# A graph and expert layer on one core: factors, routing and scores of one batch interleaved on VectorE

## Chip, cores and metric
One core of a Trainium2 chip. The time is the device time of one execution in microseconds; the metric is the median of several executions.

## What is computed
The input is x (32 graphs of 256 nodes, 128 features) with an adjacency of 0 and 1 for each graph. Two layers, each with a residual:

```
xn = layernorm(x); h = xn @ W.T
e  = leaky(h @ a_left [:, None] + h @ a_right [None, :]), slope 0.2; masked where adj == 0
x  = x + softmax(e) @ h
xn2 = layernorm(x); logits = xn2 @ Wg + bg; the two best of 8 experts, softmax over those two
x  = x + sum over the two of w_e * (gelu(xn2 @ W1[e] + b1[e]) @ W2[e] + b2[e])
```

## The kernel before
The 8192 rows are taken in eight batches (NB = 8) of four graphs (G = 4), eight tiles of 128 rows each (BT = 8). The first stage does attention, second norm and routing for them, and writes each row twice, once for each expert that it goes to, into a table in HBM sorted by expert. The second stage walks over 71 tiles of 256 such rows, runs the expert on them and scatters the results. The last adds them up. The second stage reads the table, so SyncE waits for all scatters of the first stage (L307 to L308) before it loads a tile.

The order of the work is written out by hand for each engine. Three batches are under way at a time: in round i, batch i is at its scores, batch j = i - 1 at its attention output and second norm, batch l = i - 2 at its routing. All engines meet by semaphores. Each engine works through its own list in order, and a wait holds up all that stands behind it on that engine.

VectorE (`batch`, L943 to L1008), in round i: reciprocal of the sums of the exponentials (L950, waits for all eight exponentials of batch j); residuals of graphs 0 and 1 (L855); masks of batch i (L825) and right scores with their row maxima (L833, two tiles for a graph); the other masks; four statistics (L883) for the first norm of batch i + 2; the logits' bias (lg, L885) and the first choice of an expert with four more statistics between its steps (L780); the second choice; residuals 2 and 3; sum of picks (L898, L899); right scores 2 and 3; destinations (L904 to L910); row maxima to `nsum` and `negm` (L842, L843); the pack of batch l (`rows`, L918 to L920); statistics of the second norm (L791); leaky on the scores (L849); aggregates (L800) and factors (L806 to L814, thirteen small dependent steps, the last being `shift`) of both norms at once; four tiles of the second norm (L862). VectorE doesn't order an operation behind the one before it by itself where one reads what the other wrote: each such pair goes by a semaphore that VectorE waits on (`Own`, L762).

ScalarE (`batch`, L488 to L529): copies of projected rows, first norm of batch i + 1 (L412), high halves of the weights (L476), high rows of the pack (L470), scaled weights (L484); then it waits for `negm` and adds the left score to eight tiles (L434), copies the pack for the second expert (L462, waits for L920), and makes the exponentials with their sums (L441), each graph behind its leaky step, with copies of transposed probabilities between (L423); then half of the second norm (L455).

TensorE: transposes of the probabilities (L619), attention (L628), transposes of the second norm (L637), projections (L603, L610), routing logits (L644), ranks (L653 to L656).

GpSimd (L381 to L386): for each batch, eight scatters for the first expert (L369, wait for L920), two subtractions for the low halves of the weights (L378), eight scatters for the second expert (wait for L462). There are two packs, used in turn. ScalarE writes a pack again only when its scatters of two batches ago have landed (L467).

SyncE loads x and the adjacency of the next batches as their buffers come free.

Of the kernel before, what the change touches and what calls it, by code (L numbers as in the profile page):

```python
# [27 lines left out]
EPS = 1e-5  # L28
SLOPE = 0.2
# [6 lines left out]
def graph_moe(nc, x, adj, W, a, Wg, bg, W1, b1, W2, b2, out):  # L36
    B, N, D = x.shape
    E, _, H = W1.shape
    TOK = B * N
    TT = TOK // P  # L40
    GT = N // P
    G = 4
    BT = G * GT
    Q = G // 2
    NB = B // G
# [26 lines left out]
    with ExitStack() as ctx:  # L72
# [680 lines left out]
        def _(dve):  # L753
# [8 lines left out]
            class Own:  # L762
# [7 lines left out]
                def __call__(self, ins):  # L770
                    self.n += 1
                    ins.then_inc(self.sem, 1)
                    dve.wait_ge(self.sem, self.start + self.n)

                def beside(self, ins, b, t):

                    self.n += 1
                    ins.then_inc(self.sem, 1)
                    if b is not None:
                        dve.bn_stats(stats[:, 0, t, :], X[:, bass.ds(b * BT + t, 1), :])  # L780
                    dve.wait_ge(self.sem, self.start + self.n)
# [7 lines left out]
            def statistics(which, b):  # L789
                for t in range(BT):  # L790
                    last = dve.bn_stats(stats[:, which, t, :], X[:, bass.ds(b * BT + t, 1), :])  # L791
                return last
# [25 lines left out]
            def mask(i, j, g):  # L818

                if g == 0:  # L820
                    dve.wait_ge(s_adj, i * 16 + 16)
                if j is not None:
                    dve.wait_ge(s_pt, j * G + (g + 1))
                at = slice(g * GT, (g + 1) * GT)
                dve.tensor_scalar(S[:, at, :], adj_sb[:, at, :], 0.0, MASKED, ALU.is_equal, ALU.mult  # L825
                                  ).then_inc(s_mask, 1)

            def right_scores(i, g):
# [5 lines left out]
                                                    ALU.add, ALU.max, rmax[:, t:t + 1])  # L834
                last.then_inc(s_s, 1)

            def row_maxima(i):

                left = h_sb[:, :, :, D].rearrange("p g t -> p (g t)")
                dve.wait_ge(s_s, i * G + G)  # L840
                dve.wait_ge(s_h, i * G + G)
                att(dve.scalar_tensor_tensor(nsum[:, :], rmax[:, :], -1.0, left, ALU.mult, ALU.subtract))  # L842
                dve.scalar_tensor_tensor(negm[:, :], nsum[:, :], SLOPE, nsum[:, :], ALU.mult, ALU.min  # L843
                                         ).then_inc(s_negm, 1)
# [6 lines left out]
            def residual(j, g):  # L851
                dve.wait_ge(s_av, j * G + (g + 1))
                for t in range(g * GT, (g + 1) * GT):
                    xt = X[:, bass.ds(j * BT + t, 1), :].rearrange("p o d -> p (o d)")
                    last = dve.scalar_tensor_tensor(xt, AR[g % 2][:, (t % GT) * P:(t % GT + 1) * P],  # L855
                                                    rsum[:, t:t + 1], xt, ALU.mult, ALU.add)
                last.then_inc(s_x1, 1)
# [12 lines left out]
            def choose(oh, m, f, b, t):  # L870

                rout.beside(dve.tensor_reduce(m[:, :], lg[:, :, :], AX, ALU.max), b, t)
                rout.beside(dve.tensor_tensor(tmp[:, :, :], lg[:, :, :], over_e(m), ALU.is_equal), b, t + 1)
                rout.beside(dve.tensor_tensor(tmp[:, :, :], tmp[:, :, :], ramp[:, :, :], ALU.mult), b, t + 2)
                rout.beside(dve.tensor_reduce(f[:, :], tmp[:, :, :], AX, ALU.max), b, t + 3)
                rout(dve.tensor_tensor(oh[:, :, :], ramp[:, :, :], over_e(f), ALU.is_equal))

            def first_choice(l, b=None):
                if b is not None:
                    dve.wait_ge(s_x, b * 16 + 16)  # L880
                    dve.sem_inc(s_vturn, 1)
                    for t in range(4):
                        dve.bn_stats(stats[:, 0, t, :], X[:, bass.ds(b * BT + t, 1), :])  # L883
                dve.wait_ge(s_lg, l + 1)
                rout(dve.tensor_tensor(lg[:, :, :], LOGITS.rearrange("p (t e) -> p t e", e=E),  # L885
                                       bg_rep[:, :].rearrange("p (o e) -> p o e", o=1).broadcast_to([P, BT, E]),
                                       ALU.add))
                choose(oh1, m1, f1, b, 4)

            def second_choice(l):  # L890
                rout(dve.scalar_tensor_tensor(lg[:, :, :], oh1[:, :, :], REJECT, lg[:, :, :], ALU.mult, ALU.add))
                choose(oh2, m2, f2, None, 0)
                dve.tensor_tensor(picks[:, :, :], oh1[:, :, :], oh2[:, :, :], ALU.add).then_inc(s_picks, 1)
                dve.tensor_tensor(gap[:, bass.ds(l * BT, BT)], m2[:, :], m1[:, :], ALU.subtract)

# [47 lines left out]
            def batch(i, j, l, more, weights=False, shared=True):  # L943


                if l is not None:
                    rout.begin(l * ROUT)
                if j is not None:
                    dve.wait_ge(s_p, j * G + G)
                    att(dve.reciprocal(rsum[:, :], psum_p[:, :]))  # L950
                    residual(j, 0)
                    residual(j, 1)
                if i is not None:
                    for g in range(G if l is None else 2):
# [12 lines left out]
                    right_scores(i, 1)  # L967
                    if l is not None:
                        mask(i, j, 2)
                        mask(i, j, 3)  # L970
                    if weights:
                        maximum(1, w2f, s_w2).then_inc(s_amax, 1)
                if l is not None:
                    first_choice(l, i + 2 if more else None)
                    second_choice(l)
                if j is not None:
                    residual(j, 2)
                    residual(j, 3)
                if l is not None:
                    picks_total(l)  # L980
                if i is not None:
                    right_scores(i, 2)
                    right_scores(i, 3)
                if l is not None:
                    destinations(l)
                if i is not None:
                    row_maxima(i)
                if more and l is None:
                    dve.wait_ge(s_x, i * 16 + 48)
                    dve.sem_inc(s_vturn, 1)  # L990
                    last = statistics(0, i + 2)
                if l is not None:
                    rows(l)
                if j is not None:
                    dve.wait_ge(s_x1, j * G + G)
                    dve.sem_inc(s_vturn, 1)
                    last = statistics(1, j)
                if i is not None:
                    for g in range(G):
                        leaky(i, g)  # L1000
                if weights:
                    scales()
                if more:
                    dve.wait_ge(s_xn, i * Q + 2 * Q)
                if more or j is not None:
                    factors(([0] if more else []) + ([1] if j is not None else []), last)
                if j is not None:
                    second_norm(j, shared)  # L1008


            norm.begin(0)
            dve.wait_ge(s_x, 16)
            factors([0], statistics(0, 0))
# [16 lines left out]
            batch(1, 0, None, True)  # L1030
            for i in range(2, NB - 2):
                norm.begin(i * NORM + 2 * NORM), att.begin(i * ATT - 1)
                batch(i, i - 1, i - 2, True)
                norm.end(), att.end(), rout.end()
            for i in (NB - 2, NB - 1):
                norm.begin(NB * NORM + (i + 2 - NB) * NORM), att.begin(i * ATT - 1)
                batch(i, i - 1, i - 2, False, shared=i < NB - 1)
            norm.begin(NB * NORM + 2 * NORM), att.begin(NB * ATT - 1)
            batch(None, NB - 1, NB - 2, False, shared=False)
            rout.begin((NB - 1) * ROUT)  # L1040
# [106 lines left out]
```

## Time and profile before
| what | value |
|---|---|
| median of 3 runs | 540.3 us (539.95 to 541.15) |
| profiled execution, its own time | 540.64 us |
| its span from first to last instruction | 538.9 us |
| busy: PE, DVE, ACT, POOL | 62%, 81%, 58%, 59% of the span |
| mean granted TensorE clock | 0.807 of full |
| chain that ended last | POOL 51%, issue 29%, DVE 5%, DMA 5% |
| of it, scatters of packed rows (L369) | 25% |
| of it, scatters of the experts' outputs (L392) | 22% |

The chain is followed back from the last instruction, at each step to what released it or to the instruction ahead of it on its engine. "issue" is time in which an engine waited for nothing that the profile shows; on POOL it is mostly the pause between two scatters. The first stage fills the span up to about 275 us, the second up to about 493.

### The profile page before, as it was taken

What the parts mean: (1) busy time and instruction counts of PE and PEld (TensorE: products, weight loads), DVE (VectorE), ACT (ScalarE), POOL (GpSimd) and SP (SyncE); (2) the same over time, 40 slices, a digit from 0 to 9 for tenths busy, and PEclk for the clock granted to TensorE, in tenths of its full rate; (3) what the DMA queues carried; (4) which work ended last, traced back from release to release, by engine and by line L of the source; (5) the groups of instructions that cost most, each with busy time, mean ns of one, the idle gap of its engine ahead of it and who ended that gap; (6) DMA issues with size and microseconds to landing.
All of it is one profiled execution on the core that took longest, in us unless ns stands there. A gap on an engine that the chain in (4) does not pass through costs nothing.

```text
span 538.9 us, 12316 instructions
## 1 busy us (share of the span) xinstructions
PE 334.7 (62%) x3465; PEld 306.5 (57%) x3465; DVE 436.1 (81%) x1304; ACT 312.4 (58%) x713; POOL 317.3 (59%) x302
## 2 busy tenths in 40 slices
PE   1646839393939485230029999999999999910000
PEld 1535739392938474230018999999999999910000
DVE  5988999989998889868009999998999999910897
ACT  3478888788888958311017767776776777600000
POOL 2000128787878788886723777777777777774000
PEclk9768797788879787755559999999999999975555
DMA  8963041424223111111425655554454443112996
GB/s 264 320 154 119 0 123 42 157 58 143 89 75 114 50 44 47 44 44 49 127 50 72 109 100 106 109 105 98 94 92 96 95 84 75 51 42 78 334 345 181
DMA packets 115313, 58.98 MB, mean 109 GB/s; under 512 B 63995, under 2 KB 108960, under 8 KB 115252
## 3 DMA queue, kind: packets, MB, share of 16 engines
q1 hardware_dynamic: 97872, 36.63, 28.8%
q0 software_dynamic: 8640, 16.87, 10.5%
q10 hardware_dynamic: 8740, 4.72, 2.9%
q8 instruction: 32, 0.52, 0.4%
q14 instruction: 29, 0.24, 0.2%
HBM read 25.85 MB, written 23.94 MB: 92 GB/s over the span
## 4 chain that ended last, share of the span: by engine, by line
POOL 51%; issue 29%; DVE 5%; DMA 5%; SPq 3%; PE 2%; ACT 2%; DVEq 1%; POOLq 1%; ACTq 0%
POOL expert_rows L369 25%; POOL expert_out L392 22%; DVE X L1116 4%; DMA X<-in_x_dram 3%; SPq L290 2%; POOL w1l L378 2%; POOL w2l L378 2%; DMA wf<-expert_out 1%; DVEq L1116 1%; POOLq L392 1%; PE bank L619 1%; ACT xn L412 1%; PE bank L628 1%; SPq L286 1%; SPq L284 1%
## 5 line engine op out<-in xcount | busy, mean ns | idle before, releaser
L392 POOL DMA_INDIRECT expert_out<-y_sb,tag x142 | 158.0, 1113 | 60.9 <-issue 42.7
L562 ACT ACTIVATE S<-bank,b1T,inv 128x256 f32<-128x256 f32 x284 | 137.4, 564 | 82.4 <-PE bank L723 82.2
L737 PE MATMUL bank<-w2h,adj_sb 128*128 x568 | 100.2, 219 | 1.3 <-DVE hl L1087 1.2
L738 PE MATMUL bank<-w2l,adj_sb 128*128 x568 | 99.8, 219 | 0.0
L739 PE MATMUL bank<-w2h,hl 128*128 x568 | 99.8, 219 | 0.0
L721 PE MATMUL bank<-xT,w1h 128*128 128x256 f16 x284 | 78.4, 276 | 31.9 <-DMA xT<-expert_rows 31.9
L1087 DVE SCALAR_TENSOR_TENSOR hl<-S,scale,adj_sb 128x1024 f16<-128x1024 f32 x71 | 91.2, 1284 | 2.5
L1085 DVE TENSOR_SCALAR adj_sb<-S,scale 128x1024 f16<-128x1024 f32 x71 | 61.9, 872 | 35.2 <-ACT S L562 32.5
L369 POOL DMA_INDIRECT expert_rows<-pack_even,target_even x64 | 68.7, 1074 | 36.3 <-issue 18.3
L369 POOL DMA_INDIRECT expert_rows<-pack_odd,target_odd x64 | 68.4, 1069 | 23.0 <-issue 20.0
L723 PE MATMUL bank<-xT,w1l 128*128 128x256 f16 x284 | 78.3, 276 | 0.0
L722 PE MATMUL bank<-xT,w1h 128*128 128x256 f16 x284 | 78.3, 276 | 0.0
L619 PE MATMUL bank<-ident,S 128*128 128x128 f32 x128 | 28.8, 378 | 58.2 <-ACT S L441 58.2
L737 PEld LDWEIGHTS bank<-w2h,adj_sb 128*128 128x128 f16 x568 | 55.5, 98 | 3.6 <-issue 2.6
L619 PEld LDWEIGHTS bank<-ident,S 128*128 128x128 f32 x128 | 21.4, 196 | 62.5 <-ACT S L441 62.5
L1116 DVE SCALAR_TENSOR_TENSOR X<-wf,wts,X 128x128 f32 x128 | 35.3, 347 | 26.1 <-DMA wf<-expert_out 23.1
L738 PEld LDWEIGHTS bank<-w2l,adj_sb 128*128 128x128 f16 x568 | 55.5, 98 | 1.5 <-issue 0.2
L739 PEld LDWEIGHTS bank<-w2h,hl 128*128 128x128 f16 x568 | 55.5, 98 | 0.0
L721 PEld LDWEIGHTS bank<-xT,w1h 128*128 x284 | 28.1, 99 | 34.7 <-issue 32.0
L628 PE MATMUL bank<-h_sb,pT 128*128 128x128 f32 x256 | 46.1, 347 | 0.6 <-DVE rmax L833 0.6
L628 PEld LDWEIGHTS bank<-h_sb,pT 128*128 128x128 f32 x256 | 42.8, 257 | 1.8 <-issue 1.0
L1096 DVE SCALAR_TENSOR_TENSOR y_sb<-bank,inv,b_rep 128x256 f32<-128x256 f32 x71 | 33.9, 478 | 1.8 <-PE bank L739 1.2
(147 smaller groups left out, 678.0 us busy)
## 6 DMA issues: line engine op xcount, KB each, us to landing
adj_sb<-in_adj_dram SPq DMA_DIRECT2D x8, 1024.0 KB
wf<-expert_out SPq DMA_DIRECT2D x32, 256.0 KB, 5.8
X<-in_x_dram SPq DMA_DIRECT2D x8, 512.0 KB, 7.8
out_dram<-X ACTq DMA_DIRECT2D x16, 256.0 KB, 5.8
expert_out<-y_sb,tag POOLq DMA_INDIRECT x142
wf<-in_L_ffn_W_dram SPq DMA_DIRECT2D x1, 2048.0 KB, 12.8
xT<-expert_rows SPq DMA_TRANSPOSE x71
tag<-expert_rows SPq DMA_DIRECT2D x71, 1.0 KB
```

The lines of the kernel that those rows point to most:

```text
L369: pool.indirect_dma_start(rows_d[:, :], bass.IndirectOffsetOnAxis(ap=targets[b % 2][:, c, t:t + 1], axis=0), packs[b % 2][:, c, t, :], Non ...
L392: pool.indirect_dma_start(y_d[:, :], bass.IndirectOffsetOnAxis(ap=tag[:, s % TS, half, :].bitcast(U32), axis=0), y_sb[:, s % YR, half * P: ...
L562: ins = act.activation(hid[:, k, c * T:(c + 1) * T], Z[k][c // 2][:, (c % 2) * T:(c % 2 + 1) * T], ACT.Gelu, bias=b1T[:, bass.ds(e * C + c ...
L628: last = pe.matmul(AR[g % 2][:, t * P:(t + 1) * P], pT[:, g, n * N + t * P:n * N + (t + 1) * P], h_sb[:, g, n, 0:D], start=(n == 0), stop= ...
L721: pe.matmul(z, hi, xT[:, s % XS, 0:T], start=True, stop=False)
L722: pe.matmul(z, hi, xT[:, s % XS, T:2 * T], start=False, stop=False)
L723: last = pe.matmul(z, lo, xT[:, s % XS, 0:T], start=False, stop=True)
L737: pe.matmul(y, hh[:, u % 4, at], hi, start=(c == 0), stop=False)
L738: pe.matmul(y, hh[:, u % 4, at], lo, start=False, stop=False)
L739: last = pe.matmul(y, hl[:, u % 4, at], hi, start=False, stop=(c == C - 1))
L1087: dve.scalar_tensor_tensor(hl[:, k, :], hid[:, s % 2, :], scale[:, 2:3], hh[:, k, :], ALU.mult, ALU.subtract).then_inc(s_split, 1)
L1116: last = dve.scalar_tensor_tensor(xt, yf[:, k, c, t, :], wts[:, c, bass.ds(q * FT + t, 1)], xt, ALU.mult, ALU.add)
```

## The change
Rounds 2 to 7 use a new function `middle` on VectorE; rounds 0, 1 and the one after the last batch keep `batch`. Nothing changes on other engines. `put` starts an operation that signals its end, without waiting; `wait` waits for all such operations of its kind. So operations of other kinds stand between a step and the wait for it. The four statistics ahead of the logits' bias move between the steps of the second choice.

```
 def put(self, ins):
+    self.n += 1
+    ins.then_inc(self.sem, 1)
+def wait(self):
+    dve.wait_ge(self.sem, self.start + self.n)
...
 def first_choice(l, b=None):
     if b is not None:
         dve.wait_ge(s_x, b * 16 + 16)
         dve.sem_inc(s_vturn, 1)
-        for t in range(4):
-            dve.bn_stats(stats[:, 0, t, :], X[:, bass.ds(b * BT + t, 1), :])
...
-def second_choice(l):
+def second_choice(l, b=None):
...
-    choose(oh2, m2, f2, None, 0)
+    choose(oh2, m2, f2, b, 0)
...
+def middle(i, j, l, more, shared):
+    rout.begin(l * ROUT)
+    dve.wait_ge(s_p, j * G + G)
+    att(dve.reciprocal(rsum[:, :], psum_p[:, :]))
+    residual(j, 0)
+    residual(j, 1)
+    mask(i, j, 0)
+    mask(i, j, 1)
+    right_scores(i, 0)
+    right_scores(i, 1)
+    mask(i, j, 2)
+    mask(i, j, 3)
+    first_choice(l, i + 2 if more else None)
+    second_choice(l, i + 2 if more else None)
+    residual(j, 2)
+    dve.wait_ge(s_picks, l + 1)
+    rout.put(dve.tensor_reduce(picks_sum[:, :], picks[:, :, :].rearrange("p t e -> p e t"), AX, ALU.add))
+    residual(j, 3)
+    rout.wait()
+    rout.put(dve.tensor_tensor(picks_before[:, :], picks_before[:, :], picks_sum[:, :], ALU.add))
...
+    dve.wait_ge(s_x1, j * G + G)
+    dve.sem_inc(s_vturn, 1)
+    norm.put(statistics(1, j))
+    right_score(i, 4)
+    norm.wait()
+    if more:
+        dve.wait_ge(s_xn, i * Q + 2 * Q)
+        dve.sem_inc(s_vturn, 1)
+    for w in which:
+        for t in range(BT):
+            last = dve.bn_aggr(mv[:, w, t, :], stats[:, w, t, :])
+    norm.put(last)
+    right_score(i, 5)
+    norm.wait()
...
```

`right_score(i, t)` is one tile of `right_scores`, with the waits of its graph ahead of the first of two. What follows, in pairs of a factor step and what stands beside it before the next wait:

| step of the factors | beside it |
|---|---|
| variance scaled (as L806) | right score 6 |
| shift right (as L807) | right score 7 |
| subtract from the constant (as L808) | copy of the picks before (as L904), slots (as L905) |
| Newton 1, first product | nsum (as L842) |
| Newton 1, second product | both products of one-hot and slot (as L907, L908) |
| Newton 1, end | negm (as L843), which releases ScalarE's additions |
| Newton 2, first product | both target reductions (as L909, L910) |
| Newton 2, second product | the pack, `rows` (L918 to L920), which releases GpSimd |
| Newton 2, end | leaky of graph 0 |
| Newton 3, first product | leaky of graph 1 |
| Newton 3, second product | leaky of graph 2 |
| Newton 3, end | leaky of graph 3 |
| shift (as L814) | nothing; then the release of both norms and `second_norm` |

```
-                batch(i, i - 1, i - 2, True)
+                middle(i, i - 1, i - 2, True, True)
...
-                batch(i, i - 1, i - 2, False, shared=i < NB - 1)
+                middle(i, i - 1, i - 2, False, i < NB - 1)
```

## Rows read from the trace of the kernel before

**Rows 1.** Timeline of POOL (start us, us, what, idle before it with releaser):
```profile
103.30 0.96 POOL L369 DMA_INDIRECT expert_rows<-pack_odd,target_odd  x1 [1.47 <-DVE target_odd L920]
104.57 3.23 POOL L369 DMA_INDIRECT expert_rows<-pack_odd,target_odd  x1 [0.30 <-issue]
...
115.52 1.16 POOL L378 TENSOR_TENSOR w1l<-wf,w1h 128x512 f16<-128x512 f32 x1
...
205.41 0.95 POOL L369 DMA_INDIRECT expert_rows<-pack_odd,target_odd  x1 [0.31 <-issue]
...
272.46 0.95 POOL L369 DMA_INDIRECT expert_rows<-pack_odd,target_odd  x1 [0.30 <-issue]
```

**Rows 2.** Timeline of DVE: starts of L920, which releases a pack:
```profile
76.86 0.17 DVE L920 CAST target_even<-target_f 128x16 uint32<-128x16 f32 x1
...
102.86 0.17 DVE L920 CAST target_odd<-target_f 128x16 uint32<-128x16 f32 x1
...
204.26 0.17 DVE L920 CAST target_odd<-target_f 128x16 uint32<-128x16 f32 x1
```

**Rows 3.** Timeline of DVE: marks of two turns of the loop:
```profile
67.27 0.21 DVE L885 TENSOR_TENSOR lg<-bank,bg_rep 128x64 f32<-128x64 f32 x1
...
93.16 0.20 DVE L885 TENSOR_TENSOR lg<-bank,bg_rep 128x64 f32<-128x64 f32 x1
...
101.56 0.17 DVE L843 SCALAR_TENSOR_TENSOR negm<-nsum 128x8 f32<-128x8 f32 x1
...
112.11 0.20 DVE L950 RECIPROCAL rsum<-psum_p 128x8 f32<-128x8 f32 x1
...
116.67 1.75 DVE L825 TENSOR_SCALAR S<-adj_sb 128x512 f32<-128x512 int32 x2
...
119.12 0.20 DVE L885 TENSOR_TENSOR lg<-bank,bg_rep 128x64 f32<-128x64 f32 x1
```

**Rows 4.** Timeline of ACT behind the negm of 101.56:
```profile
101.77 3.30 ACT L434 ACTIVATE S<-S,h_sb 128x256 f32<-128x256 f32 x8 [0.21 <-DVE negm L843]
...
111.05 0.19 ACT L441 ACTIVATION_READ_ACCUMULATOR S<-S,negm 128x1 f32 x1
```

**Rows 5.** Timeline of PE: routing of two batches:
```profile
65.22 1.92 PE L644 MATMUL bank<-wg,xn2T 128*128 128x8 f32 x16
...
116.32 2.08 PE L644 MATMUL bank<-wg,xn2T 128*128 128x8 f32 x16
```

**Rows 6.** Timeline of DVE: steps of the two choices:
```profile
93.40 0.22 DVE L872 TENSOR_REDUCE m<-lg 128x8 f32<-128x64 f32 x1
93.53 0.29 DVE L780 BATCH_NORM_STATS2 stats<-X 128x6 f32<-128x128 f32 x1
93.73 0.21 DVE L873 TENSOR_TENSOR tmp<-lg,m 128x64 f32<-128x64 f32 x1
...
95.21 0.22 DVE L872 TENSOR_REDUCE m<-lg 128x8 f32<-128x64 f32 x1
95.47 0.22 DVE L873 TENSOR_TENSOR tmp<-lg,m 128x64 f32<-128x64 f32 x1
```

**Rows 7.** Timeline of DVE: what the change moves around negm:
```profile
97.75 0.26 DVE L898 TENSOR_REDUCE picks_sum<-picks 128x8 f32<-128x64 bf16 x1
...
98.43 0.42 DVE L833 CUSTOM_DVE_ANT_0 S<-S,bank 128x256 f32<-128x256 f32 x1 [0.22 <-DVE picks_before L899]
...
99.45 0.42 DVE L833 CUSTOM_DVE_ANT_0 S<-S,bank 128x256 f32<-128x256 f32 x1 [0.26 <-issue]
...
100.14 0.40 DVE L904 CAST picks_before<-picks_before 128x8 bf16<-128x8 f32 x1
...
102.94 1.63 DVE L791 BATCH_NORM_STATS2 stats<-X 128x6 f32<-128x128 f32 x8
...
106.89 1.16 DVE L800 BATCH_NORM_AGGREGATE mv<-stats 128x2 f32<-128x6 f32 x16
...
111.08 1.11 DVE L862 TENSOR_SCALAR xn<-X,mv,rstd 128x128 f32<-128x128 f32 x4 [0.25 <-DVE shift L814]
```

More of the change, by code:

```diff
@@ L773, in __call__, with put @@
                     dve.wait_ge(self.sem, self.start + self.n)
+                def put(self, ins):
+                    self.n += 1
+                    ins.then_inc(self.sem, 1)
+                def wait(self):
+                    dve.wait_ge(self.sem, self.start + self.n)
                 def beside(self, ins, b, t):
@@ L835, in right_scores, with right_score @@
                 last.then_inc(s_s, 1)
+            def right_score(i, t):
+                g = t // GT
+                if t % GT == 0:
+                    dve.wait_ge(s_mask, i * G + (g + 1))
+                    dve.wait_ge(s_hr, i * G + (g + 1))
+                    dve.sem_inc(s_vturn, 1)
+                done_ = dve.tensor_tensor_reduce(S[:, t, :], S[:, t, :], AR[g % 2][:, N:2 * N], 1.0, -3e38,
+                                                 ALU.add, ALU.max, rmax[:, t:t + 1])
+                if t % GT == GT - 1:
+                    done_.then_inc(s_s, 1)
             def row_maxima(i):
@@ L974, in batch @@
                     first_choice(l, i + 2 if more else None)
-                    second_choice(l)
+                    second_choice(l, i + 2 if more else None)
                 if j is not None:
@@ L1008, in batch, with newton_r, newton_n @@
                     second_norm(j, shared)
+            def middle(i, j, l, more, shared):
[11 more added lines that the diff above has]
+                first_choice(l, i + 2 if more else None)
+                second_choice(l, i + 2 if more else None)
+                residual(j, 2)
[4 more added lines that the diff above has]
+                rout.put(dve.tensor_tensor(picks_before[:, :], picks_before[:, :], picks_sum[:, :], ALU.add))
+                which = ([0] if more else []) + [1]
+                at = slice(which[0], 2)
+                var, r, n = mv[:, at, :, 1], rstd[:, at, :], newton[:, at, :]
+                dve.wait_ge(s_x1, j * G + G)
[5 more added lines that the diff above has]
+                    dve.wait_ge(s_xn, i * Q + 2 * Q)
+                    dve.sem_inc(s_vturn, 1)
+                for w in which:
[4 more added lines that the diff above has]
+                norm.wait()
+                norm.put(dve.tensor_scalar(var, var, EPS, float(1 << 26), ALU.add, ALU.mult))
+                right_score(i, 6)
+                norm.wait()
+                norm.put(dve.tensor_scalar(r.bitcast(I32), var.bitcast(I32), 1, None, ALU.logical_shift_right))
+                right_score(i, 7)
+                norm.wait()
+                norm.put(dve.tensor_scalar(r.bitcast(I32), r.bitcast(I32), -1.0, float(0x5F3759DF),
+                                           ALU.mult, ALU.add))
+                dve.wait_ge(s_rank, l + 1)
+                rout.wait()
+                dve.tensor_copy(picks_before16[:, :], picks_before[:, :])
+                rout.put(dve.tensor_tensor(slot[:, :, :], RANK.rearrange("p (t e) -> p t e", e=E), region[:, :, :],
+                                           ALU.add))
+                norm.wait()
+                def newton_r(grown):
+                    norm.put(dve.scalar_tensor_tensor(r, n, 3.0 * grown * grown, r, ALU.subtract, ALU.mult,
+                                                      reverse0=True))
+                def newton_n(first):
+                    norm.put(dve.tensor_tensor(n, r if first else n, var if first else r, ALU.mult))
+                left = h_sb[:, :, :, D].rearrange("p g t -> p (g t)")
+                newton_n(True)
+                dve.wait_ge(s_s, i * G + G)
+                dve.wait_ge(s_h, i * G + G)
+                att.put(dve.scalar_tensor_tensor(nsum[:, :], rmax[:, :], -1.0, left, ALU.mult, ALU.subtract))
+                norm.wait()
+                newton_n(False)
+                rout.wait()
+                dve.tensor_tensor(oh1[:, :, :], oh1[:, :, :], slot[:, :, :], ALU.mult)
+                rout.put(dve.tensor_tensor(oh2[:, :, :], oh2[:, :, :], slot[:, :, :], ALU.mult))
+                norm.wait()
+                newton_r(1.0)
+                att.wait()
+                dve.scalar_tensor_tensor(negm[:, :], nsum[:, :], SLOPE, nsum[:, :], ALU.mult, ALU.min
+                                         ).then_inc(s_negm, 1)
+                norm.wait()
+                newton_n(True)
+                rout.wait()
+                dve.tensor_reduce(target_f[:, 0, :], oh1[:, :, :], AX, ALU.add)
+                rout.put(dve.tensor_reduce(target_f[:, 1, :], oh2[:, :, :], AX, ALU.add))
+                norm.wait()
+                newton_n(False)
+                rout.wait()
+                rows(l)
+                norm.wait()
+                newton_r(2.0)
+                leaky(i, 0)
+                norm.wait()
+                newton_n(True)
+                leaky(i, 1)
+                norm.wait()
+                newton_n(False)
+                leaky(i, 2)
+                norm.wait()
+                newton_r(16.0)
+                leaky(i, 3)
+                norm.wait()
+                norm(dve.scalar_tensor_tensor(shift[:, at, :], mv[:, at, :, 0], -1.0, r, ALU.mult, ALU.mult))
+                for w in which:
+                    dve.sem_inc((s_rstd, s_rstd2)[w], 1)
+                second_norm(j, shared)
```

## Prediction
> **What bounds the kernel now.** I read the chain that ended last first: it runs through the scatters of GpSimd (POOL), first those of the packed rows, later those of the experts' outputs. So I opened POOL's timeline. Its last scatter of packed rows starts at 272.46, and stage two (the experts) hangs on that landing [rows 1]. A pack here is the pair of buffers that one batch of rows is written to, released by L920. A batch costs POOL sixteen scatters of 1.27 us from start to start, two low-weight subtractions of 2.24 us together, and a stall of about 2.3 us in one scatter (3.23 us against 0.95 of the others): 24.4 us. From the second to the fourth pack it waits for each one: 1.48 us idle before 103.30, of which 0.30 is its usual gap [rows 1]. From the scatter at 205.41, the first of pack 5 (counted from 0), no scatter waits for a pack any more. So the time of the kernel follows the moment at which pack 5 is there: 67.05 us of POOL's own work lie between 205.41 and 272.46, and nothing else of the first stage reaches stage two.
>
> The packs come at 76.86, 102.86, ..., 204.26 [rows 2], five intervals of 25.48 us on average (the first three 26.0 to 25.85, the last two about 24.8). What makes an interval? VectorE (DVE) has nearly no idle time there, which looks like a DVE bound. But there is a loop around it through two other engines, and its slack is the question. I follow one turn, from the logits' bias (L885) on: lg starts at 93.16, negm (L843) at 101.56, that is **8.40 us of DVE** [rows 3]. ScalarE (ACT) answers 0.21 later with eight additions (3.30 us), copies the pack, then makes eight exponentials with their sums, the last read at 111.05 for 0.19 [rows 4]: end 111.24, which is **9.68 us** after negm. In all six batches this piece is 9.67 or 9.68. DVE takes those sums up in the reciprocal at 112.11 [rows 3], so the loop has only 0.87 us of slack at this place. From there PE turns, projects and routes; the last routing matmul ends at 116.32 + 2.08 = 118.40 [rows 5], 7.16 after the exponentials (the other four turns: 6.2 to 6.9, mean of five 6.64). The masks of the same stretch end at 118.34: the pair takes 1.75 us where it takes about 0.75 where POOL is quiet, since POOL's subtractions run at 115.52 [rows 1, 3]. Then come four statistics and lg at 119.12. One turn: 8.40 + 9.68 + 7.88 = 25.96.
>
> **The change, part by part.** All of it is on DVE; no DMA, no semaphore of another engine and no step of POOL's, ACT's or PE's order changes. What moves is when each release comes. The new order puts between lg and negm what before came after the pack: the second norm's statistics, the aggregates and six steps of the factors. It puts the pack, the leaky steps and the last Newton steps behind negm.
>
> Prices. Two dependent small operations start 0.26 apart (95.21, 95.47 [rows 6]); with a statistic between them 0.33 (93.40, 93.53, 93.73) [rows 6]. So a statistic in such a gap adds about 0.07. A factor step of 16 columns occupies 0.08 where the next one doesn't depend on it (102.86 to 102.94 for L920 and what follows [rows 2, 7]), against 0.21 to 0.23 in the chain: the thirteen steps from the end of the aggregates (106.89 + 1.16) to 111.08 take 3.0 us [rows 7].
>
> Between lg and negm, for a batch with a next one to prepare:
> - today 8.40;
> - four statistics between the steps of the second choice: +0.30;
> - the sum of picks goes under the residuals: 97.75 to 98.43 was 0.68 [rows 7], about 0.22 is left: -0.46;
> - statistics of the second norm, eight at 0.19: +1.56 (102.94, 1.63 [rows 7]); the wait for the residuals ahead of them is now exposed. The trace has no such wait; its nearest rows are the idle 0.22 and 0.25 behind a completion with semaphore instructions (98.43, 111.08 [rows 7]). Bounds 0 and 0.4; I take 0.25;
> - aggregates 1.16 [rows 7] with a wait ahead, 1.26;
> - two steps beside right scores: +0.15. The idle 0.26 before 99.45 [rows 7], between the last two pairs of right scores, goes (PE is now long done), and some of it stays as waits beside factor steps: -0.18, between -0.26 and +0.15;
> - from the cast at 100.14 [rows 7] to negm was 1.42. Out go the two target reductions, in come four more steps that hide beside slots and products: 0.92, so -0.50.
>
> Sum: 8.40 + 0.30 - 0.46 + 1.56 + 0.25 + 1.26 + 0.15 - 0.18 - 0.50 = **10.78 us**. For batches 6 and 7, without statistics for a later batch (eight at 0.07) and with half the aggregates (-0.58): 9.60.
>
> Negm to the end of the exponentials stays 9.68: leaky steps now start about 2.0 us after negm and end by 4.8, and ACT wants the first only behind its additions, 3.5 us after negm, and the pack copy of about 1 us. The pack is released 1.8 us after negm (before 1.3), in time for that copy.
>
> Exponentials to lg: the four statistics ahead of lg are gone (-0.78), and DVE starts when the sums are there, 0.87 earlier than now. But PE's routing isn't there before 6.64 on average, and the masks still meet POOL's subtractions. With no collision 6.64; with today's, where the masks end, 7.1. Between them: 6.9. Where the masks wait for a full 2.24 us pair it would be up to 8.2; that is the upper end.
>
> The new turn: 10.78 + 9.68 + 6.9 = 27.36, and 26.18 for batches 6 and 7. Five intervals: 3 x 27.36 + 2 x 26.18 = 134.4, against 127.4 today: **+7.0 us**. So DVE, though it works less, is late for negm, and then stands idle before the reciprocal: it is through with everything about 6.1 us after negm and waits until 9.7.
>
> First pack: routing ended at 65.22 + 1.92 = 67.14 [rows 5], so lg can't start earlier than now (67.27 [rows 3]) although its four statistics are gone. It stands 10.78 + 1.81 after lg instead of 9.6: **+2.9 us**; if routing were ready sooner than its modelled end, 2.1.
>
> Pack 5 comes 9.9 later, at 214.2. POOL, which came 1.15 after it, then waits for it and starts 0.44 after it as at 102.86 and 103.30 [rows 1, 2]: 214.6 against 205.41, **+9.2 us**. The leaky steps, now apart from each other, may stall POOL for 0.5 to 2.5 us instead of its 1.6 in this batch; I take no difference. Packs 6 and 7 follow at some 21 us, under POOL's 24 and 22.6, so they stay hidden. In the batches before, POOL's stall is covered by its new wait of about 3 us. The profiled execution took 540.64, 0.34 over the median 540.3; 540.64 + 9.2 = 549.8, and against the median **549.5 us**.
>
> **A rule of the skill.** The rows above show that an independent DVE operation starts 0.13 us after one that lasts 0.22 [rows 6]. The Trainium skill, in VectorE: DVE Perf Modes, "The DRAIN you can't avoid", says that the next operation doesn't start before the pipeline is empty, and its rules for authors advise counting operations, not semaphores. By it the interleaving would hide nothing, and the sum would be that of the second rival below.
>
> **Rivals.**
> First, the loop doesn't bind, and the change is **not slower**. The place is the reciprocal: if its sums were there when DVE comes, a turn would fall under POOL's own 24.4 and POOL would lose its three waits, 3 x 1.18 = 3.5 us, against +2.9 or +2.1 for the first pack: 540.64 - 0.6 to - 1.4, some 539 to 540. It decides at a turn of 25.5 us, the present mean. For it: DVE saves some 2.5 us per batch (thirteen steps at 0.13 and the choice). Against it: 9.68 can't shrink, routing has never come under 6.2, and lg to negm would have to be below 9.6 in every batch.
> Second, small operations don't overlap with their partners. Then each of nine steps before negm costs 0.13 more, 1.2 per turn, six times: 549.5 + 7 = 556.5. The pairs in the choice speak against it; that right scores write an accumulator is the one thing the trace doesn't show beside a factor step.
> Third, POOL's subtractions meet the masks or the choice later and fuller than now, 0.6 to 1.3 us more per turn: 552.5 to 556. The masks start 12.7 us after the pack, the subtractions 11.1 to 13.1, depending on the stall; for it, that they are this close.
> Fourth, the turn is at its low end (6.64, no exposed wait): 2.5 to 4 us less, 545.5 to 547.
>
> **Chances.** Forecast with its small errors (547 to 552.5) 0.60; low end 0.15; collision 0.12; no overlap 0.06; not slower 0.07. The range 545 to 553.5 holds the forecast, the low end and part of the collision. A measurement of this kernel tells from no change about 0.2%, 1.1 us. Not slower splits into faster 0.04 and same 0.03; slower 0.93.
>
> **What would show it.** Right: idle time of DVE before the reciprocal L950 released by ACT's exponentials, 3 to 4 us in each of five batches; L920 starts 27.4 apart, then 26.2, the first near 79.8; negm 10.8 after lg; POOL waiting about 3 us before each of packs 1 to 5, and its last scatter near 281.7. Wrong: no idle time before L950, or packs under 25.5 apart. A pair of right score and factor step longer than 0.45 speaks for the second rival; masks of over 2 us for the third.

## The result: 547.8 us, slower by 1.3%
The changed kernel takes 547.84 us (median of 4 runs, 546.86 to 548.25) against 540.72 (4 runs); the ratio is 1.013 with an interval of 1.011 to 1.015. The profiled execution took 546.86, with a span of 545.1.

The waits of VectorE in the changed kernel, over the stretch of rounds 2 to 7 (line waited for, us in total, times, longest):

```profile
DVE rsum L1031 <- ACT S L441: 17.6, 5, 3.6
DVE X L873 <- PE bank L628: 4.5, 5, 1.1
```

Line 1031 is the new reciprocal. Before, VectorE never waited there [rows 3]; now it idles 3.5 us in each of five rounds, for the exponentials. Then it waits up to 1.1 us more for TensorE's attention output. One turn of the loop on VectorE (start, us, what):

```profile
66.06 0.23 DVE L901 TENSOR_TENSOR lg<-bank,bg_rep 128x64 f32<-128x64 f32 x1 [0.59 <-PE bank L644]
...
73.23 1.16 DVE L1062 BATCH_NORM_AGGREGATE mv<-stats 128x2 f32<-128x6 f32 x16
74.31 0.39 DVE L850 CUSTOM_DVE_ANT_0 S<-S,bank 128x256 f32<-128x256 f32 x1
...
74.62 0.17 DVE L1066 TENSOR_SCALAR mv<-mv 128x16 f32<-128x16 f32 x1
74.70 0.41 DVE L850 CUSTOM_DVE_ANT_0 S<-S,bank 128x256 f32<-128x256 f32 x1
...
76.31 0.17 DVE L1082 SCALAR_TENSOR_TENSOR rstd<-newton,rstd 128x16 f32<-128x16 f32 x1
76.39 0.16 DVE L1101 SCALAR_TENSOR_TENSOR negm<-nsum 128x8 f32<-128x8 f32 x1
...
78.19 0.17 DVE L936 CAST target_even<-target_f 128x16 uint32<-128x16 f32 x1
...
81.47 1.11 DVE L880 TENSOR_SCALAR xn<-X,mv,rstd 128x128 f32<-128x128 f32 x4 [0.27 <-DVE shift L1125]
86.09 0.20 DVE L1031 RECIPROCAL rsum<-psum_p 128x8 f32<-128x8 f32 x1 [3.50 <-ACT S L441]
...
93.03 0.23 DVE L901 TENSOR_TENSOR lg<-bank,bg_rep 128x64 f32<-128x64 f32 x1 [0.53 <-PE bank L644]
```

Read it against [rows 3]. The logits' bias (lg) comes at 66.06, negm (L1101) at 76.39: 10.33 us, against 8.40. The aggregates (73.23) and the first factor steps (74.62) now stand ahead of negm. Each hides well: from step L1066 at 74.62 the right score starts 0.08 later. The pack is released at 78.19, 12.13 after lg, against 9.70. From negm to the last exponential it is again 9.67, so the reciprocal runs at 86.09, although VectorE was through at 82.6. The next lg comes at 93.03, an interval of 26.97, against 25.9.

POOL in the changed kernel:

```profile
78.68 1.53 POOL L369 DMA_INDIRECT expert_rows<-pack_even,target_even  x1 [19.13 <-DVE target_even L936]
80.52 1.45 POOL L369 DMA_INDIRECT expert_rows<-pack_even,target_even  x1 [0.30 <-issue]
...
105.60 1.23 POOL L369 DMA_INDIRECT expert_rows<-pack_odd,target_odd  x1 [3.66 <-DVE target_odd L936]
107.14 1.07 POOL L369 DMA_INDIRECT expert_rows<-pack_odd,target_odd  x1 [0.30 <-issue]
...
133.28 1.23 POOL L369 DMA_INDIRECT expert_rows<-pack_even,target_even  x1 [5.16 <-DVE target_even L936]
...
213.82 1.23 POOL L369 DMA_INDIRECT expert_rows<-pack_odd,target_odd  x1 [4.04 <-DVE target_odd L936]
...
279.65 0.95 POOL L369 DMA_INDIRECT expert_rows<-pack_odd,target_odd  x1 [0.30 <-issue]
```

It waits 3.4 to 5.0 us beyond its usual 0.30 before each of packs 1 to 5, where before it waited 1.2 or nothing [rows 1]. The first scatters of a pack take 1.53 and 1.45, or 1.23 and 1.07, us, where one took 3.23 before [rows 1]. Without a stall a scatter takes 0.96. The last scatter of rows starts at 279.65 against 272.46.

The turns of all kernels (the experiments e1 to e10 are told below), worked out from the starts in their timelines, in us. The first three columns of numbers are means over the turns of packs 0 to 4. Then come the start of the first pack, the time from pack 0 to pack 5, and the start of POOL's last scatter of rows:

| kernel | lg to negm | negm to end of exponentials | end to next lg | first pack | packs 0 to 5 | last scatter |
|---|---|---|---|---|---|---|
| before | 8.3 | 9.67 | 7.5 | 76.86 | 127.40 | 272.46 |
| changed | 10.1 | 9.66 | 7.5 | 78.19 | 135.19 | 279.65 |
| e1_negm_first | 7.5 | 12.7 | 7.2 | 82.27 | 135.71 | 285.11 |
| e2_wait_at_once | 12.1 | 9.67 | 6.8 | 82.98 | 141.88 | 292.23 |
| e3_stats_early | 9.4 | 9.67 | 7.2 | 77.75 | 131.08 | 275.54 |
| e4_both_first | 7.9 | 10.3 | 6.3 | 77.35 | 121.04 | 266.12 |
| e5_small_parts | 8.8 | 9.76 | 7.0 | 76.70 | 126.94 | 272.65 |
| e6_copy_late | 10.1 | 8.72 | 7.1 | 79.14 | 128.58 | 274.76 |
| e7_before_copy_late | 8.9 | 8.98 | 8.2 | 76.83 | 131.87 | 276.85 |
| e8_all | 8.1 | 8.96 | 7.5 | 77.50 | 122.25 | 266.81 |
| e9_fill | 8.0 | 8.71 | 7.0 | 77.94 | 118.09 | 263.46 |
| e10_before_fill | 8.7 | 8.72 | 7.7 | 78.30 | 125.38 | 271.84 |

How the difference adds up between the two profiled executions: the first pack 1.33 later, five intervals 7.79 longer, so pack 5 is 9.12 later. POOL came 1.15 behind that pack before and now follows 0.44 behind it: 8.41. Its last three batches take 65.83 us instead of 67.05: 7.19. What follows takes 265.45 instead of 266.44: 6.2, which is 545.1 - 538.9.

Two executions, of e4 at 540.21 and of e7 at 547.68, ran over 1.5% above the fastest of their kernel; the ratios below leave them out, the medians keep them.

### The profile page after: what moved, and what is told of

It is laid out like the page before. It is cut to its first block, busy times and chain, and to the rows that moved or that the text cites. A ratio compares the mean times of both kernels' runs of the same rounds, so it can differ in the third digit from the quotient of the medians.

```text
span 545.1 us, 12320 instructions
## 1 busy us (share of the span) xinstructions
PE 333.6 (61%) x3465; PEld 304.8 (56%) x3465; DVE 425.8 (78%) x1304; ACT 312.5 (57%) x713; POOL 306.2 (56%) x302
## 4 chain that ended last, share of the span: by engine, by line
POOL 48%; issue 32%; DVE 5%; PE 4%; ACT 2%; DMA 2%; DVEq 1%; POOLq 1%; SPq 0%; ACTq 0%
POOL expert_rows L369 23%; POOL expert_out L392 22%; DVE X L1235 4%; POOL w1l L378 2%; POOL w2l L378 2%; DVEq L1235 1%; POOLq L392 1%; ACT S L434 1%; PE bank L619 1%; ACT xn L412 1%; DMA wf<-expert_out 1%; PE bank L610 1%; PE bank L721 1%; DMA xT<-expert_rows 0%; PE bank L628 0%
## 5 line engine op out<-in xcount | busy, mean ns | idle before, releaser
L369 POOL DMA_INDIRECT expert_rows<-pack_even,target_even x64 | 63.6, 994 | 46.1 <-DVE target_even L936 28.0
L369 POOL DMA_INDIRECT expert_rows<-pack_odd,target_odd x64 | 62.6, 978 | 32.7 <-issue 19.7
L628 PE MATMUL bank<-h_sb,pT 128*128 128x128 f32 x256 | 43.3, 330 | 0.7 <-DVE rmax L840 0.7
L628 PEld LDWEIGHTS bank<-h_sb,pT 128*128 128x128 f32 x256 | 40.3, 243 | 1.9 <-issue 1.1
```

The source lines that it names most:

```text
L369: pool.indirect_dma_start(rows_d[:, :], bass.IndirectOffsetOnAxis(ap=targets[b % 2][:, c, t:t + 1], axis=0), packs[b % 2][:, c, t, :], Non ...
L628: last = pe.matmul(AR[g % 2][:, t * P:(t + 1) * P], pT[:, g, n * N + t * P:n * N + (t + 1) * P], h_sb[:, g, n, 0:D], start=(n == 0), stop= ...
```

## The experiments
All ratios below are against the kernel before, measured beside each on the same chip: 541.26 us with e1 to e4, 540.90 with e5 to e8, 541.30 with e9 and e10.

**e1_negm_first: negm early, pack late.** In `middle`:
```
 rout.put(... picks_before ...)
+right_scores(i, 2)
+right_scores(i, 3)
+row_maxima(i)
...
-norm.put(statistics(1, j))
-right_score(i, 4)
-norm.wait()
+norm(statistics(1, j))
...
-att.put(... nsum ...)
...
-dve.scalar_tensor_tensor(negm ...)
```
The other right scores leave their places beside factor steps in the same way.

> Edit to the changed kernel: right scores 2 and 3 and the row maxima (nsum, negm) go ahead of the second norm's statistics; everything else, the late pack too, stays. Loop theory (an interval is lg to negm, negm to the end of the exponentials, exponentials to lg): negm comes 7.4 us after lg instead of 10.3, but ScalarE is busy with scaled weights until about 8.7 after lg, so an interval falls from 27.0 to 27.8 to about 25.4, the pack stays some 12 us after lg, and the time is 539 (537 to 542). Rival, the interleaving itself (its waits and pairs) costs the time: 547 to 549. Rival, the late pack costs it, whatever negm does: 546 to 549.

Measured 551.26 us, ratio 1.019 (1.015 to 1.022). My loop theory missed by 12 us, and the second rival was nearer. ScalarE's timeline shows why (start, us, what, idle before it with releaser):

```profile
76.72 3.28 ACT L434 ACTIVATE S<-S,h_sb 128x256 f32<-128x256 f32 x8
82.48 1.06 ACT L462 ACTIVATE pack_even<-pack_even 128x1024 f32<-128x1024 f32 x1 [2.48 <-DVE target_even L936]
83.44 0.49 ACT L441 ACTIVATE S<-S,negm 128x256 f32<-128x256 f32 x1
```

Negm did come 7.6 us after lg. But between ScalarE's additions and its exponentials stands the copy of the pack (L462), and that waited 2.48 us for the late pack. From negm to the last exponential it became 12.8 us. So the loop has two gates on VectorE, negm and the pack, and I had only watched one. In the change itself the pack is in time (1.8 us after negm, with the copy due 3.4 after).

**e2_wait_at_once: the order of the change without overlap.** In `Own.put`:
```
 ins.then_inc(self.sem, 1)
+dve.wait_ge(self.sem, self.start + self.n)
```

> Edit to the changed kernel: the same order, but VectorE waits for each step before it starts the one beside it. Loop theory with overlap: some ten steps ahead of negm cost 0.13 us more each, so lg to negm grows by about 1.3, each of five intervals by as much and the first pack by 1.3 to 1.8: 554 to 557. What is lost behind negm costs nothing, since VectorE idles 3.5 us before the reciprocal; that idle time shrinks. Rival, an operation starts only when the pipeline is empty, so nothing was hidden: 547 to 549. Rival, the idle time of VectorE absorbs all of it: 547 to 549.

Measured 558.28 us, ratio 1.031 (1.028 to 1.034). Lg to negm is 12.4 us in the first turns, 2.0 more than in the change, where I expected 1.3. The places that I had not counted are the right scores and statistics, which now wait as well:

```profile
77.83 0.17 DVE L1067 TENSOR_SCALAR mv<-mv 128x16 f32<-128x16 f32 x1
78.22 0.42 DVE L851 CUSTOM_DVE_ANT_0 S<-S,bank 128x256 f32<-128x256 f32 x1 [0.22 <-DVE mv L1067]
...
79.86 0.17 DVE L1093 SCALAR_TENSOR_TENSOR nsum<-rmax,h_sb 128x8 f32<-128x8 f32 x1
80.07 0.18 DVE L1087 TENSOR_TENSOR newton<-newton,rstd 128x16 f32<-128x16 f32 x1
```

The right score behind step L1067 (77.83) starts 0.39 later instead of 0.08; nsum and the Newton step behind it were 0.11 apart and are 0.21 apart. So the interleaving hides about 2 us ahead of negm, and is worth some 10 us of time in this order (ratios 1.031 and 1.013). It isn't what makes the change slow.

**e3_stats_early: same work as before, one block earlier.** In `batch` of the kernel before:
```
     picks_total(l)
+early = i is not None and l is not None
+if early:
+    dve.wait_ge(s_x1, j * G + G)
+    dve.sem_inc(s_vturn, 1)
+    last = statistics(1, j)
 if i is not None:
     right_scores(i, 2)
...
-if j is not None:
+if j is not None and not early:
     dve.wait_ge(s_x1, j * G + G)
```

> Edit to the kernel before: in rounds 2 to 7 the eight statistics of the second norm go from behind the pack to ahead of right scores 2 and 3. No instruction is added or taken away. Loop theory: lg to negm 8.4 + 1.7, of which the loop's slack of 0.87 takes some; an interval grows by 0.8 to 1.5, the first pack by 1.7, idle time of about 1 us appears before the reciprocal: 545 to 549. Rival, VectorE's amount of work bounds it, so that only the first pack is late and partly hidden: 541 to 542.

Measured 544.07 us, ratio 1.0057 (1.0034 to 1.008): slower by 2.8 us with not one instruction more. The way from pack 0 to pack 5 is 3.7 us longer (131.1 against 127.4), and that is what an amount-of-work bound can't give. The time lies just under my range, since lg to negm grew by some 1.1 where I expected 1.7: 0.5 us of the statistics fell into gaps between right scores. The reciprocal, never idle before, now idles 0.29 to 0.93 us for the exponentials in four rounds.

**e4_both_first: negm and the pack ahead of all norm work.** In `middle`, behind the sum of picks:
```
+right_scores(i, 2)
+right_scores(i, 3)
+(copy of picks before, slots; nsum; products; negm; target reductions; rows(l))
+norm.put(statistics(1, j)), leaky(i, 0), norm.wait()
+(aggregates, put), leaky(i, 1), norm.wait()
+(L806, put), leaky(i, 2), norm.wait()
+(L807, put), leaky(i, 3), norm.wait()
+(the ten remaining factor steps, each waited for at once)
```

> Edit to the changed kernel: after the picks come right scores 2 and 3, row maxima beside the destinations, then the pack; the second norm's statistics, aggregates and factor steps come last, beside the leaky steps where there is one. Loop theory: negm some 7.5 us after lg, ScalarE free at 8.7, an interval of about 25.3, the first pack about 9 us after lg: 537 (535 to 539), under the kernel before. Rival, the order around negm does not matter: 547. Rival, VectorE's work bounds the interval at 25.9 as it seemed before: 540 to 541.

Measured 535.91 us, ratio 0.988 (0.984 to 0.992), though single runs spread from 531.6 to 540.2. The time is in my range, but the interval behind it was mis-sized: 24.2 us from pack to pack, where I expected 25.3. It does the changed kernel's work with fewer steps hidden, in another order, and its ratio is 0.988 where that of the change is 1.013.

**e5_small_parts: only what stands ahead of the factors.** In the kernel before:
```
-        for t in range(4):
-            dve.bn_stats(stats[:, 0, t, :], ...)
...
-    choose(oh2, m2, f2, None, 0)
+    choose(oh2, m2, f2, b, 0)
...
     residual(j, 2)
+    (wait for picks; picks_sum, no wait)
     residual(j, 3)
-    picks_total(l)
+    (wait for picks_sum; picks_before)
```

> Edit to the kernel before: only the small parts of the change, that is four statistics between the steps of the second choice instead of ahead of the bias, and the sum of picks between residuals 2 and 3. Factors, pack, negm and leaky steps stay where they were. VectorE's work falls by 0.49 + 0.45 us a round, and what stands ahead of negm falls by 0.15, so nothing is late. Theory, before the change VectorE's work and not the loop sets the interval, with 0.87 us of slack in the loop: the first three intervals fall from 25.9 to about 25.0, the time to 537.5 (536.5 to 539) against 541. Rival, the loop already bound before: no gain, 540 to 541.

Measured 539.91 us, ratio 0.9976 (0.9962 to 0.999): 1.0 to 1.3 us instead of 3.4. Neither theory. In every other round lg to negm grew to 9.25, with 0.97 us idle between right scores 2 and 3. The next experiment has the same gap, only wider.

**e6_copy_late and e7_before_copy_late: one edit on ScalarE, in the changed kernel and in the kernel before.**
```
-if l is not None:
-    second_pack(l)
 for g in range(G):
     probs(i, g)
     if g >= 1:
         turned_probs(i, g - 1)
+if l is not None:
+    second_pack(l)
 turned_probs(i, 3)
```

> Edit to the changed kernel, on ScalarE alone: the copy of the pack (0.95 us), which stands between the additions and the exponentials, goes behind the exponentials, into the idle time ahead of the last copy of probabilities. Loop theory: negm to the end of the exponentials falls from 9.66 to 8.7, VectorE's idle time before the reciprocal from 3.5 to 2.5, each of five intervals by 0.95, and the time by 4.8 to 543 (542 to 544.5). VectorE's instructions are the same. Rival, VectorE's new order costs the time by its own work or waits: 547 to 549.

> The same edit on ScalarE in the kernel before. Theory: there the loop has 0.87 us of slack at the reciprocal and VectorE sets the interval, so the time stays, 540.3 to 541.5. Rival, the loop through ScalarE bound before too: 4 to 5 us less, 536 to 537.

e6 measured 541.05 us, ratio 1.000 (0.998 to 1.002), 1 us under my range: an edit that touches nothing on VectorE takes back the loss, 1.3% or some 7 us between medians. Its waits:

```profile
DVE rsum L1031 <- ACT S L441: 12.9, 5, 2.6
```

That is 2.6 us a round instead of 3.5, as expected; five times 0.95 give 4.75. The two profiled executions are only 4.7 us apart (546.86 and 542.19): five intervals are 6.6 us shorter, 4.7 of it on ScalarE and 1.9 between the exponentials and lg, but the first pack came 0.95 later, and POOL took back 0.8. The 1.9 us go with the masks. In the changed kernel the first pair of masks had run into POOL's subtractions, because POOL was through its first eight scatters sooner (first VectorE, then POOL):

```profile
115.45 3.27 DVE L832 TENSOR_SCALAR S<-adj_sb 128x512 f32<-128x512 int32 x2
...
120.69 0.20 DVE L901 TENSOR_TENSOR lg<-bank,bg_rep 128x64 f32<-128x64 f32 x1
```
```profile
115.82 1.17 POOL L378 TENSOR_TENSOR w1l<-wf,w1h 128x512 f16<-128x512 f32 x1
```

3.27 us for a pair that takes 0.75 to 0.95 undisturbed. With the loop 0.95 shorter, the pair at 114.27 was over (0.84 us) before POOL's subtraction at 116.17, and the second pair took 1.87. In another turn of e6 the second pair took 3.06, so the collisions only became smaller.

e7 measured 544.10 us, ratio 1.004 (1.001 to 1.007): 2 to 3 us slower, where I expected no change. Its trace contradicts both theories. The exponentials were ready 0.7 earlier, and the reciprocal came no sooner, as I said; but VectorE lost time later in the round. TensorE between 118.85 and 126.3, and the same three stretches by windows (us, busy time and count of PE, PEld, DVE, ACT, POOL, then granted clock):

```profile
118.85 0.61 PE L603 MATMUL bank<-wT,xnT 128*128 128x129 f32 x4
123.06 1.15 PE L610 MATMUL bank<-xnT,wr_rep 128*128 128x256 f32 x2 [3.61 <-DVE X L855]
...
124.36 1.21 PE L603 MATMUL bank<-wT,xnT 128*128 128x129 f32 x4
125.36 1.06 PE L610 MATMUL bank<-xnT,wr_rep 128*128 128x256 f32 x2
```
```profile
114.80:119.40 4.60, 4.60 (x42) 4.46 (x40) 4.57 (x15) 4.55 (x12) 4.10 (x5) 1.00 0.06 18
119.40:123.00 3.60, 0.06 (x1) 0.00 (x0) 3.36 (x19) 0.95 (x2) 2.69 (x4) 1.00 0.91 286
123.00:126.90 3.90, 3.84 (x21) 3.05 (x21) 1.93 (x10) 1.72 (x3) 2.99 (x4) 0.56 0.78 249
```
```profile
126.61 0.42 DVE L833 CUSTOM_DVE_ANT_0 S<-S,bank 128x256 f32<-128x256 f32 x1 [1.32 <-issue]
```

TensorE had no work for 3.6 us; then it projected at a granted clock of 0.56, close to the lower of its two levels (1.2 GHz of 2.4), and projection 3 took 1.06 us instead of 0.60. VectorE waited 1.32 us for it between right scores 2 and 3 (the row says "issue", since the projection isn't named as releaser). In the kernel before the idle stretch of the same place was 2.2 us, and the clock stayed at 1.00:

```profile
121.10:123.30 2.20, 0.06 (x1) 0.00 (x0) 1.99 (x11) 0.95 (x2) 1.59 (x3) 1.00 1.02 352
123.30:125.60 2.30, 2.27 (x21) 1.85 (x21) 1.79 (x9) 1.53 (x3) 1.69 (x3) 1.00 1.13 345
```

In two turns of e5 it is between: 2.8 us without work, then 0.71. The length of this idle time alone doesn't decide it, though: one turn earlier in e7 TensorE had no work for 2.9 us, and the clock stayed at 1.00.

```profile
94.30:97.20 2.90, 0.00 (x0) 0.00 (x0) 2.66 (x15) 0.86 (x2) 2.21 (x3) 1.00 1.00 323
97.20:99.80 2.60, 2.33 (x21) 1.85 (x21) 2.09 (x11) 1.83 (x4) 1.99 (x3) 1.00 1.01 318
```

In the last turn of e7 it was 0.50 after 2.3 us, and in the changed kernel once 0.54 after 2.05. What else decides is open. Where the clock fell in e7, lg to negm is 9.74, 9.66 and 9.55 us, where it didn't 8.31 and 8.40 (8.48 where it fell to 0.75), and this stretch makes up the 4.5 us that the way from pack 0 to pack 5 is longer than before. Why TensorE's idle time is 3.6 us here is in the chain: its routing ended 1.4 us earlier relative to lg, while the residual that releases it hangs on VectorE.

**e8_all: e4 with ScalarE relieved.** In e4_both_first: the copy as in e6; `scaled_weights(j)` directly behind `turned_first(i + 1, 0)`; leaky of graph 0 ahead of the statistics, of graphs 2 and 3 tile by tile, beside aggregates and three steps.

> Edit to the kernel with negm and the pack first (e4_both_first): copy of the pack behind the exponentials, scaled weights ahead of the copy of graph 2 on ScalarE (so that it is free when negm comes), leaky of graph 0 straight behind the pack, leaky of graphs 2 and 3 by tiles, which hides one more factor step. Theory: with negm first the loop and VectorE's work are level at 24.1 to 24.2 us, so that relieving ScalarE alone gives no more than 0.2 us an interval and the time is 533 to 536. Rival, the loop still binds there: an interval falls by 1 us or more until POOL's own 23 us binds, 530 to 532.

Measured 535.28 us, ratio 0.988 (0.985 to 0.992), as the theory had it. ScalarE gave 1.3 us a turn (negm to the end of the exponentials, 10.3 to 9.0), and the stretch from there to the next lg took 1.2 of it back (6.3 to 7.5). In one turn VectorE also stood idle 1.44 us between right scores 2 and 3.

**e9_fill and e10_before_fill: work for the gap.** In e8_all (and alike in e7_before_copy_late):
```
 right_scores(i, 2)
+dve.wait_ge(s_x1, j * G + 2)
+dve.sem_inc(s_vturn, 1)
+statistics(1, j, range(0, 4))
 right_scores(i, 3)
...
-norm.put(statistics(1, j))
+norm.put(statistics(1, j, range(4, 8)))
```

> Edit to e8_all: four of the second norm's eight statistics (graphs 0 and 1) go from behind the pack between right scores 2 and right scores 3, where VectorE stands idle 0.4 to 1.4 us for TensorE's last projection. Theory: that idle time is TensorE's, so the four statistics (0.78 us) cost nothing there where the gap is over 0.8 us, and VectorE has up to 0.78 us less to do behind the pack: 532.5 (531 to 534.5) against 535.3. Rival, the gap is not what holds e8_all (POOL or the exponentials do): 535 to 536.5.

> Edit to e7_before_copy_late (the kernel before with the late copy, 544.1): the same four statistics between right scores 2 and 3. Theory: what made that kernel slower is TensorE's projection at a lower granted clock (0.56 after 3.6 us without work, against 1.00 after 2.2 us in the kernel before), which leaves VectorE idle up to 1.3 us between right scores 2 and 3. With four statistics there, that idle time is used: 0.5 to 0.8 us less a round, 541 (539.5 to 542.5). Rival, something else in the late copy costs the time (ScalarE's order itself): 544 or more, since negm then comes 0.8 later.

e9 measured 532.45 us, ratio 0.983 (0.982 to 0.985), the fastest kernel of the study: 3% under the changed one. e10 measured 539.44 us, ratio 0.996 (0.994 to 0.998), some 4 us less than e7, and just below the range. But in e10 there was no gap to fill: TensorE's idle time ahead of that projection is 1.1 to 2.2 us in all six turns, the clock behind it 1.00, and projection 3 takes 0.60. How much of the 4 us is the filling and how much the clock isn't separated. What is left of the idle time in front of the right scores in e9:

```profile
DVE lg L908 <- PE bank L644: 2.8, 1, 2.8
...
DVE S L840 <- issue: 0.9, 5, 0.2
DVE S L840 <- PE bank L610: 0.8, 2, 0.6
```

The first line belongs to the last routing (208.61). Ahead of right scores 2 and 3 there are 0.9 us in five waits against 4.5 us in ten of e8. The packs of e9 come 23.85, 23.87, 23.85, 23.32 and 23.20 apart, evenly, with the second pair of masks meeting POOL's subtractions in every turn (1.8 to 2.3 us). POOL's sixteen scatters and two subtractions alone are 22.45 (from the subtraction at 207.09 to that at 229.54).

## Why the prediction came out as it did
- **That negm would be late and the loop bind.** Shown. The idle time before the reciprocal is 3.50 to 3.59 us in five rounds (forecast 3 to 4); e6 takes 0.95 of it away on ScalarE alone and the ratio falls from 1.013 to 1.000; e3 makes the kernel before slower by moving one block.
- **Negm to the end of the exponentials.** Forecast 9.68, measured 9.66 or 9.67 six times.
- **Lg to negm.** Forecast 10.78 and 9.60, measured 10.33 to 10.45 and 9.21 to 9.27. The term was too long by 0.4: I put 0.25 for the wait ahead of the second norm's statistics, 0.10 for the one ahead of the aggregates and 0.15 beside right scores; the rows show 0.15, 0 and 0.
- **Exponentials to the next lg.** Forecast 6.9, measured 6.97, then 7.31 to 7.67. Too short by 0.4 to 0.8 in four of five turns. I had put the collision of masks and subtractions at the second pair of masks; in four of five turns it came at the first pair (3.1 to 3.4 us), since POOL's stall was 0.4 to 1.1 us and not 1.6 to 2.3. This is the third rival, in half of its size. That five intervals of 135.2 come so near to the forecast 134.4 is luck: this error and the one of lg to negm nearly cancel.
- **First pack.** Forecast +2.9 (its terms give 3.0), measured +1.33. Of this, 1.11 is not the change: round 2 starts at 61.29 instead of 62.40, out of a stretch whose code is the same (62.02 in e3, 62.58 in e4, 63.27 in e9); what moves it I did not settle. The other 0.45 is the shorter lg to negm.
- **From pack 5 on.** Forecast +9.2 for the scatters' end, measured +8.41 at their start and +7.19 at their end. The step that failed is that POOL's stall would make no difference: the second scatter of pack 5 took 2.54 us before, and now the first two take 1.23 and 1.05, which is 1.2 us less. It goes with the leaky steps standing apart, but that alone isn't the reason: in e3_stats_early the four stand in a row directly behind the pack, and its scatters are held up by only 0.2 and 0.1 us. What sizes the stall stays open. First VectorE, then POOL in e3:

```profile
103.16 2.86 DVE L849 SCALAR_TENSOR_TENSOR S<-S 128x512 f32<-128x512 f32 x4
```
```profile
103.53 1.15 POOL L369 DMA_INDIRECT expert_rows<-pack_odd,target_odd  x1 [2.50 <-DVE target_odd L920]
104.98 1.07 POOL L369 DMA_INDIRECT expert_rows<-pack_odd,target_odd  x1 [0.30 <-issue]
```
- **Behind the last scatter.** Forecast no difference, measured 0.99 us less. The code there is the same in all kernels, and their twelve traces give 264.3 to 267.8, so the difference lies within their scatter.
- **The whole sum.** Forecast +9.2 for the profiled execution, measured +6.2: 1.6 less at the first pack, 0.8 more in the intervals, 1.2 less in POOL's last three batches, 1.0 less behind. Of the 3.0 us, 2.1 (the start of round 2 and the time behind the last scatter) come from stretches that the change doesn't touch.
- **The second rival** (no overlap, 556.5) fell by the rows of the change and by e2. The Trainium skill, in VectorE: DVE Perf Modes, "Two Vector instructions with no wait between them", says that a held instruction starts only when every earlier one has finished; and "The DRAIN you can't avoid" itself adds that one which is not held starts earlier, a sentence that the prediction left out. The 0.08 us between a factor step and its partner agree with that, and not with the rule as the prediction put it.
- **The first rival** (not slower) fell for its reason: VectorE's busy time did fall, from 436.1 to 425.8 us or 81% to 78% of the span, but the time saved went into idle time behind negm. POOL's own 24.4 us per batch, on which the time of this rival rests, was added up wrongly: its terms give 24.9, and the trace has 24.85 (180.56 to 205.41).

The theory behind the prediction was too narrow in two places, which the study found and the prediction didn't need: the pack is a second gate of the same loop (e1), and TensorE's projection 3 a third (e5, e7). What stays open: why single runs of e4_both_first spread over 8 us, while those of e9_fill lie within 1.7, and what beside the length of TensorE's idle time lets its clock fall. That the masks' collisions come and go from run to run is only argued.

## What to carry to other kernels
An engine that is 81% busy, and hardly ever idle in its main stage, can still be one step of a loop through other engines. Before reordering it, look for the instruction that releases the others, measure from there round to the next wait on the same engine, and compare the slack (here 0.87 us) with what the new order puts ahead of that instruction (here 1.9 us). Hidden steps are worth their time behind the releasing instruction only as far as the loop allows, and ahead of it they cost even when they hide well: put the releases first, then fill.

## What the runs showed of the hardware
- Four leaky steps in a row (two inputs, both in SBUF) behind eight statistics stalled a scatter on POOL for 2.3 us in the kernel before. It ended at 107.80, 0.8 us behind the last of them (row below). The same four with a small step between them stalled two scatters by 0.3 and 0.1 us, or 0.6 and 0.5. In a row directly behind the pack (e3) they stalled two by 0.2 and 0.1 and took 2.86 us themselves instead of 2.48. The Trainium skill, in SBUF — State Buffer, "Who interferes with whom", describes an exclusive lock on a port pair that VectorE and GpSimd share; the masks that last until POOL's subtractions are over (3.27 instead of 0.8 us) agree with it. Which of two engines waits, and how long, is not shown.

```profile
104.49 2.48 DVE L849 SCALAR_TENSOR_TENSOR S<-S 128x512 f32<-128x512 f32 x4
```
- TensorE's granted clock in the stretch after an idle time of 2.2 us was 1.00, after 2.8 us 0.71, after 3.6 us 0.56; but also 1.00 after 2.9 us, and 0.50 and 0.54 after 2.3 and 2.05. Making VectorE or ScalarE quicker at one place lengthened that idle time in e5 and e7, and VectorE then stood idle up to 1.3 us a round for projection 3.
